# Cross-attention and an NF4 feed-forward layer on eight cores: the pieces of w3 recut, and every engine's order anew

### What does this kernel compute?

```python
# per batch: x (128, 512), context (128, 512); 32 query heads, 8 key/value heads of 128
x = x + attention(layernorm(x), context, mask)   # q, k rms-normed per head; softmax; out projection
def nf4_quant_dequant(w):                        # for w1, w2 (1376, 512) and w3 (512, 1376)
    flat = w.reshape(-1, 64)
    absmax = max(abs(flat), axis=1)
    idx = searchsorted((CODE[:-1] + CODE[1:]) * 0.5, flat / where(absmax == 0, 1, absmax))
    return (CODE[idx] * absmax).reshape(w.shape) # CODE: 16 levels from -1 to 1
h = silu(layernorm(x) @ dq1.T) * (layernorm(x) @ dq2.T)
out = x + h @ dq3.T
```

### Which lines change?

The six pieces of w3 have 15, 15, 16, 12, 16 and 12 blocks in place of 15, 15, 16, 16, 15 and 9, so that the piece in the mask lane (chunk 14) is shorter and two in the chain lane (15 and 16) are longer. The order of loads and all ticks are new. ScalarE computes 26 of the chains' terms in place of 21, and no longer normalises chunk 16; VectorE does. TensorE begins with 24 products of the identity that nothing reads. Two semaphore waits are added ahead of sums of squares. The diff, cut to the tables that differ most at the start, with all that isn't a table whole:

```diff
-W3_BLOCKS = [15, 15, 16, 16, 15, 9]
+W3_BLOCKS = [15, 15, 16, 12, 16, 12]
...
-RUN_UP = 0
+RUN_UP = 24
 TERM_STEP = [0, 1, 2, 4, 5, 8, 9]
-LOADS = [('chunk', 0), ('ctx', 0), ('first_slab', 0), ('chunk', 4), ('first_slab', 1), ('first_slab', 2), ('chunk',
-         6), ('small', 0), ('chunk', 1), ('first_slab', 3), ('chunk', 12), ('slab', 1), ('x', 0), ('slab', 2),
-         ('chunk', 13), ('chunk', 14), ('slab', 3), ('chunk', 3), ('chunk', 15), ('mask', 0), ('slab', 4), ('chunk',
-         11), ('chunk', 5), ('chunk', 16), ('slab', 5), ('chunk', 10), ('slab', 6), ('slab', 7), ('slab', 8),
-         ('chunk', 8), ('slab', 10), ('slab', 9), ('slab', 11), ('chunk', 9), ('chunk', 2), ('slab', 12), ('slab',
-         13), ('chunk', 7), ('slab', 15), ('slab', 14), ('slab', 17), ('slab', 16), ('slab', 18), ('slab', 19)]
+LOADS = [('chunk', 0), ('small', 0), ('chunk', 4), ('chunk', 1), ('ctx', 0), ('x', 0), ('first_slab', 1),
+         ('first_slab', 2), ('first_slab', 0), ('chunk', 6), ('first_slab', 3), ('slab', 1), ('chunk', 12), ('mask',
+         0), ('slab', 2), ('slab', 3), ('slab', 4), ('chunk', 3), ('slab', 5), ('chunk', 13), ('slab', 7), ('chunk',
+         5), ('slab', 6), ('chunk', 8), ('chunk', 2), ('chunk', 14), ('slab', 8), ('slab', 9), ('chunk', 10), ('slab',
+         10), ('slab', 11), ('chunk', 16), ('chunk', 9), ('slab', 12), ('slab', 13), ('slab', 14), ('chunk', 11),
+         ('slab', 15), ('chunk', 15), ('slab', 16), ('chunk', 7), ('slab', 17), ('slab', 18), ('slab', 19)]
 AT = {
-    "absmax": [0, 32, 445, 123, 9, 137, 23, 432, 232, 373, 166, 134, 41, 147, 112, 201, 468],
-    "add_mask": [[10, 21, 25, 28, 42, 44, 49, 54], [74, 77, 86, 93, 115, 120, 124, 138], [149, 159, 170, 186, 192,
...
-    "count_mask": [[7, 11, 14, 20, 22, 24, 31], [34, 39, 47, 50, 63, 79, 100], [111, 125, 139, 143, 173, 183, 188],
...
-    "key_weight": [38],
-    "norm_act": [None, None, None, None, None, None, None, None, None, None, None, None, None, None, None, None, 736],
-    "norm_dve": [4, 48, 490, 205, 19, 294, 87, 528, 305, 480, 277, 504, 119, 250, 460, 539],
-    "project_kv": [[5, 12, 33, 37], [60, 65, 70, 83], [89, 98, 102, 110], [113, 135, 150, 154]],
-    "queries": [[126, 132, 141, 145], [174, 176, 179, 182], [208, 228, 234, 237], [284, 288, 291, 295], [349, 353,
...
-    "term_act": [[None, None, None, None, 107, 128, 136], [203, 206, None, None, 230], [None, 285, None, None, 352,
-        None, 375], [413], [580, None, None, None, None, 620], [664, 668], [719, 714, None, None, None, None, 755],
-        [None, 766, None, None, 783, 785, 793]],
...
+    "absmax": [0, 14, 411, 160, 8, 231, 57, 495, 279, 381, 315, 433, 89, 195, 401, 491, 419],
+    "add_mask": [[13, 16, 22, 28, 31, 35, 38, 42], [55, 59, 64, 68, 75, 97, 100, 104], [121, 162, 168, 176, 187, 190,
...
+    "count_mask": [[9, 11, 15, 17, 25, 30, 33], [40, 44, 58, 60, 70, 73, 85], [88, 92, 124, 154, 157, 173, 183], [189,
...
+    "key_weight": [2],
+    "norm_dve": [5, 29, 487, 182, 36, 323, 71, 588, 299, 453, 353, 554, 113, 216, 616, 655, 678],
+    "project_kv": [[45, 49, 56, 72], [78, 84, 87, 91], [111, 114, 117, 126], [131, 135, 141, 145]],
+    "queries": [[148, 153, 155, 159], [184, 194, 198, 203], [218, 227, 239, 241], [303, 306, 308, 312], [348, 359,
...
+    "term_act": [[None, None, None, None, 112, 115], [None, None, None, None, None, None, 240], [270, 265, None, None,
+        293, 314], [402, 396, None, None, None, 446, 465], [None, None, None, None, 540, None, 583], [648, 638, None,
+        None, 674, 680], [None, 711, None, None, 729, 740, 745], [768, 761, None, None, 782, 784, 791]],
+    "norm_act": [],
...
@@ -818,6 +817,7 @@
 
             def square_k(n):
                 act.wait_ge(kv_ready, n + 1)
+                wait(act, k_squared, n)
                 sums_of_squares(ssq[:, n, :], kv_ps[n]).then_inc(k_squared, 1)
 
             def store_k(n):
@@ -847,6 +847,9 @@
                 act.wait_ge(q_ready, g + 1)
                 if g < 2:
                     act.wait_ge(k_rk, g + 1)
+                if g == 0:
+                    act.wait_ge(k_squared, 2)
+                wait(act, q_squared, g)
                 wait(act, q_rq, g - 1)
                 sums_of_squares(ssq[:, g % 2, :], proj_ps).then_inc(q_squared, 1)
 
```

More of the change, by code:

```diff
@@ L168 @@
-AT = {
-    "absmax": [0, 32, 445, 123, 9, 137, 23, 432, 232, 373, 166, 134, 41, 147, 112, 201, 468],
-    "add_attention": [637],
-    "add_eps_k": [52, 92],
-    "add_eps_q": [160, 200, 258, 325, 398, 454, 503, 572],
-    "add_mask": [[10, 21, 25, 28, 42, 44, 49, 54], [74, 77, 86, 93, 115, 120, 124, 138], [149, 159, 170, 186, 192,
[3 rows of a table removed]
-    "chain": [[71, 78, 99, 84, 96, None, 108, 116, None, None, 156, 151, 177, 189], [None, None, 210, 215, 185, None,
[5 rows of a table removed]
[L183 to L190, removed]
-    "count_mask": [[7, 11, 14, 20, 22, 24, 31], [34, 39, 47, 50, 63, 79, 100], [111, 125, 139, 143, 173, 183, 188],
[L192 to L200, removed]
-    "key_weight": [38],
[L202 to L208, removed]
-    "norm_act": [None, None, None, None, None, None, None, None, None, None, None, None, None, None, None, None, 736],
-    "norm_dve": [4, 48, 490, 205, 19, 294, 87, 528, 305, 480, 277, 504, 119, 250, 460, 539],
[L211 to L215, removed]
-    "project_kv": [[5, 12, 33, 37], [60, 65, 70, 83], [89, 98, 102, 110], [113, 135, 150, 154]],
-    "queries": [[126, 132, 141, 145], [174, 176, 179, 182], [208, 228, 234, 237], [284, 288, 291, 295], [349, 353,
[L218 to L234, removed]
-    "term_act": [[None, None, None, None, 107, 128, 136], [203, 206, None, None, 230], [None, 285, None, None, 352,
-        None, 375], [413], [580, None, None, None, None, 620], [664, 668], [719, 714, None, None, None, None, 755],
-        [None, 766, None, None, 783, 785, 793]],
[L238 to L247, removed]
@@ new lines @@
+AT = {
+    "absmax": [0, 14, 411, 160, 8, 231, 57, 495, 279, 381, 315, 433, 89, 195, 401, 491, 419],
+    "add_attention": [633],
+    "add_eps_k": [82, 102],
+    "add_eps_q": [169, 214, 271, 330, 384, 448, 504, 562],
+    "add_mask": [[13, 16, 22, 28, 31, 35, 38, 42], [55, 59, 64, 68, 75, 97, 100, 104], [121, 162, 168, 176, 187, 190,
[3 rows of a table added]
+    "chain": [[43, 54, 63, 83, 74, None, 99, 122, None, 129, 132, 137, 142, 152], [164, 149, 158, 210, 156, 228, 175,
[5 rows of a table added]
+    "copy_oT": [229, 280, 325, 389, 455, 509, 564, 615],
+    "copy_pT": [215, 267, 318, 370, 435, 497, 555, 605],
+    "copy_q": [167, 212, 252, 320, 373, 438, 494, 551],
+    "copy_qT": [177, 226, 284, 328, 386, 454, 511, 566],
+    "copy_v": [133, 161],
+    "count_chain": [[37, 48, 52, 65, 101, 107, 120], [134, 140, 146, 151, 179, 186, 204], [230, 233, 245, 255, 286,
+        288, 298], [309, 333, 337, 363, 415, 424, 457], [462, 481, 489, 521, 526, 556, 569], [595, 621, 630, 635, 664,
+        671, 686], [697, 703, 706, 714, 724, 733, 736], [749, 751, 754, 756, 775, 779, 786]],
+    "count_mask": [[9, 11, 15, 17, 25, 30, 33], [40, 44, 58, 60, 70, 73, 85], [88, 92, 124, 154, 157, 173, 183], [189,
+        199, 219, 222, 237, 276, 301], [342, 347, 350, 358, 368, 374, 392], [399, 406, 421, 431, 468, 471, 486], [502,
+        513, 517, 531, 559, 576, 580], [599, 601, 608, 617, 624, 627, 642], [653, 656, 667, 677, 689, 693, 701]],
+    "down": [[774, 778, 781], [783, 789, 794], [797, 800, 803], [807, 809, 810]],
+    "exp": [193, 248, 305, 355, 410, 475, 535, 589],
+    "gate_or_up": [[[669, 672, 675, 679], [685, 690, 699, 705]], [[None, None, None, None, 709, 716, 720, 732], [None,
+        None, None, None, 735, 738, 741, 744]], [[None, None, None, None, None, None, None, None, 747, 753, 755],
+        [None, None, None, None, None, None, None, None, 759, 764, 770]]],
+    "hidden": [728, 760, 776],
+    "key_weight": [2],
+    "layer_norm": [[47, 66, 103], [639, 643, 654]],
+    "mask_of_one": [10, 41, 108, 202, 331, 414, 508, 597, 666],
+    "mask_of_pair": [[12, 18, 21, 26, 32, 34, 39], [46, 51, 61, 69, 79, 80, 93], [127, 136, 147, 166, 180, 188, 192],
+        [205, 242, 254, 258, 275, 291, 311], [349, 361, 365, 378, 393, 407, 408], [425, 445, 459, 473, 479, 483, 505],
+        [533, 549, 552, 570, 575, 582, 592], [607, 614, 623, 640, 644, 646, 649], [668, 691, 694, 696, 710, 715,
+        717]],
+    "max_scores": [191, 244, 296, 351, 404, 472, 530, 585],
+    "norm_dve": [5, 29, 487, 182, 36, 323, 71, 588, 299, 453, 353, 554, 113, 216, 616, 655, 678],
+    "norm_k": [95, 116],
+    "norm_p": [206, 257, 313, 362, 423, 484, 547, 600],
+    "one_over_sum": [200, 253, 310, 360, 418, 482, 543, 596],
+    "project": [[236, 246, 256, 259], [289, 294, 297, 300], [334, 343, 344, 356], [397, 400, 403, 409], [463, 466,
+        470, 480], [514, 525, 536, 545], [568, 581, 586, 593], [619, 622, 626, 628]],
+    "project_kv": [[45, 49, 56, 72], [78, 84, 87, 91], [111, 114, 117, 126], [131, 135, 141, 145]],
```

(32 more changed lines are left out.)

### What did one profiled run look like?

How to read it: one execution, slowest core, us unless ns; L and a number is a source line. 1 busy time by engine, 2 the same in 40 slices (tenths; PEclk the granted TensorE clock), 3 DMA queues, 4 the chain that set the end, 5 groups by cost and what they waited for, 6 DMA issues and landing times.

```text
span 216.8 us, 4554 instructions; the slowest of 8 cores (211.8 to 216.8 us)
## 1 busy us (share of the span) xinstructions
PE 197.0 (91%) x1664; PEld 143.8 (66%) x1664; DVE 194.8 (90%) x343; ACT 189.5 (87%) x378; POOL 29.8 (14%) x30
## 2 busy tenths in 40 slices
PE   0099998899899989999999999899999999999994
PEld 0057673657476664866775557648766998879994
DVE  1568998969999999989989999997999999999991
ACT  8548899788799999899989899998999999996751
POOL 1000214003010310230040332502000410000000
PEclk9999999999999999999999999999999999999999
DMA  7799999965963580558634707915000000000001
GB/s 160 136 369 329 326 329 298 313 208 145 251 195 100 187 200 6 187 141 252 197 97 159 231 2 216 302 67 197 0 3 0 0 5 0 3 0 2 0 3 48
DMA packets 7029, 30.69 MB, mean 142 GB/s; under 512 B 992, under 2 KB 1632, under 8 KB 4576
## 3 DMA queue, kind: packets, MB, share of 16 engines
q1 hardware_dynamic: 7008, 30.41, 46.4%
HBM read 30.15 MB, written 0.26 MB: 140 GB/s over the span
## 4 chain that ended last, share of the span: by engine, by line
PE 62%; DMA 17%; issue 11%; DVE 6%; POOL 1%; SPq 1%; DVEq 0%; POOLq 0%
PE code_ps L529 14%; DMA slab<-in_slabs 12%; PE attn_ps L611 12%; PE proj_ps L573 7%; DMA w_nat<-in_wff 5%; PE attn_ps L682 3%; PE proj_ps L667 3%; PE code_ps L533 3%; PE s_ps L667 3%; PE turn_ps L667 3%; PE turn_ps L509 2%; PE s_ps L592 2%; PE s_ps L604 2%; PE wT_ps L653 2%; PE wT_ps L509 2%
## 5 line engine op out<-in xcount | busy, mean ns | idle before, releaser
L756 ACT ACTIVATE mask_counts<-w_nat 128x1024 int16<-128x1024 f32 x63 | 65.0, 1053 | 6.2 <-DVE masks L960 3.6
L529 PEld LDWEIGHTS code_ps<-ident_s,masks 128*128 128x128 f16 x960 | 56.9, 98 | 19.0 <-issue 16.9
L529 PE MATMUL code_ps<-ident_s,masks 128*128 128x128 f16 (+1 forms) x960 | 61.0, 219 | 0.3 <-DVE w12T L987 0.2
L767 ACT ACTIVATE chain_counts<-w_nat 128x1024 int16<-128x1024 f32 (+2 forms) x56 | 53.7, 988 | 1.9 <-DVE pos L1006 1.1
L1208 POOL TENSOR_TENSOR rq<-ssq,minus_half 128x4 f32<-128x4 f32 x10 | 19.7, 1966 | 106.7 <-DVE ssq L1075 93.0
L573 PE MATMUL proj_ps<-slab,xT 128*128 128x512 f32 x64 | 31.5, 605 | 2.4 <-DMA slab<-in_slabs 2.4
L611 PE MATMUL attn_ps<-slab,ctx_sb 128*128 128x512 f32 x64 | 31.4, 601 | 1.2 <-DMA slab<-in_slabs 1.2
L923 DVE TENSOR_REDUCE safe<-w_nat 128x16 f32<-128x1024 f32 (+2 forms) x17 | 20.0, 1176 | 11.7 <-DMA w_nat<-in_wff 11.7
L960 DVE TENSOR_SCALAR masks<-mask_counts 128x1024 int16<-128x1024 int16 x63 | 25.4, 423 | 1.4 <-PE code_ps L529 1.4
L549 PE MATMUL proj_ps<-slab,ctx_sb 128*128 128x512 f32 x16 | 9.8, 720 | 10.7 <-DMA slab<-in_slabs 10.7
L943 DVE TENSOR_TENSOR w_nat<-w_nat,rmax 128x1024 f32<-128x1024 f32 (+1 forms) x16 | 19.3, 1207 | 0.0
(11 more groups left out here) (99 smaller groups left out, 323.4 us busy)
## 6 DMA issues: line engine op xcount, KB each, us to landing
slab<-in_slabs SPq DMA_DIRECT2D x19, 1024.0 KB, 9.3
w_nat<-in_wff SPq DMA_DIRECT2D x13, 512.0 KB, 8.5
w_nat<-in_wff SPq DMA_DIRECT2D x3, 480.0 KB, 13.5
slab<-in_slabs SPq DMA_DIRECT2D x4, 256.0 KB, 10.1
w_nat<-in_wff SPq DMA_DIRECT2D x1, 288.0 KB, 15.1
ctx_sb<-in_ctxT SPq DMA_DIRECT2D x1, 256.0 KB, 4.6
x_sb<-in_x SPq DMA_DIRECT2D x1, 256.0 KB, 13.7
out<-slab SPq DMA_DIRECT2D x1, 256.0 KB, 2.0
```

The source lines that it names most:

```text
L529: mm = pe.matmul(code_bank(a, h)[:, k * P:k * P + tile_rows(c)], mask[:, at:at + P], ident_s[:, s, 0:tile_rows(c)], start=(i == 0 and k == ...
L756: act.activation(to, w, ACT.Relu, bias=bias, scale=scale).then_inc(mask_counted, 1)
L767: act.activation(chain_counts[:, n % CHAIN_RING, 0:chunk_cols(c)], chunk_ap(c), ACT.Relu, bias=bias, scale=scale)\
```

### What were the times without the change?

| | before |
|---|---|
| median of 3 executions | 219.32 us |
| fastest | 219.28 us |
| the profiled execution | 218.68 us |
| span of its slowest core | 216.8 us (cores 211.8 to 216.8 us) |
| TensorE matmul busy | 197.0 us (91%) |
| VectorE busy | 194.8 us (90%) |
| ScalarE busy | 189.5 us (87%) |
| GpSimd busy | 29.8 us (14%) |
| bytes read from HBM | 30.15 MB |

### What did the forecast say?

The prediction took TensorE as closest to binding, with its losses at the start. Minus 1.6 us, minus 2 to 4 at the start and plus 1.5 to 2.5 given back made about minus 3 us: 216.3 us, range 213.0 to 220.5.

### Did it help?

Run time went down by 3.6%.

| | before | after |
|---|---|---|
| median | 219.30 us | 211.15 us |
| profiled execution | 218.68 us | 211.18 us |
| span of the slowest core | 216.8 us (cores 211.8 to 216.8) | 209.3 us (cores 206.2 to 209.3) |
| TensorE busy | 197.0 us | 200.7 us, 7.2 of them run-up |
| VectorE busy | 194.8 us | 193.1 us |

The changed kernel takes 0.964 of the time before (95% interval 0.9615 to 0.9664), 8.2 us less.

The account below looks back on a forecast made before the run.

Parts of the forecast that it names:

- The terms as forecast: Whole kernel: minus 1.6 us, minus 2 to 4 at the start, plus 1.5 to 2.5 given back; about minus 3 us.
- TensorE's unbroken run at 160 to 180 us: Late stretch where TensorE works without a break and VectorE and ScalarE are full; read as TensorE closest to binding.
- The start: First 20 us: three chunks load before the context; second chunk some 4 us earlier, TensorE's real work about 2 us earlier.
- The run-up products: TensorE's beginning: 24 products take 3 to 5 us of idle time, cost nothing, and may bring back 1 to 2 us.
- or twice that: Price of each run-up product at the beginning: 0.11 us as in the last stage, or double.
- The pieces of w3: Mask lane: four blocks fewer save a quarter of 30 products of 0.216 us, 1.6 us of TensorE.
- given back: Where ScalarE or a late slab holds TensorE: 1.5 to 2.5 us of the gain lost again.
- a debit: ScalarE: five more terms add 4.7 us, a lost normalisation saves about 2; 2.7 us more work.
- The way to the other side: Keys and values come several microseconds later, attention ends last, full ScalarE can't catch up: some 223 us; slower chance 0.06.

### Why was the prediction wrong?

The forecast was 216.3 us, with a range down to 213.0; the kernel took 211.15. The direction was right, the size 3.0 us in place of 8.2. The terms as forecast add up to 2.6 us at their middle, which was rounded up to 3.

**The main cause.** The new order of loads and the new ticks fit each other, so that TensorE no longer runs dry behind the start. From 20 to 200 us the slowest core's TensorE idled 6.1 us before and 0.2 us after; for the median of the eight cores it was 3.3 us and 0.2. The other part is less work: after 20 us TensorE was busy 3.4 us less on the median core and 1.6 us less on the slowest. With the old pieces of w3 and without the run-up products, the new orders with the 26 terms still took 210.8 us against 219.3.

One entry shows how an order makes such waits: with the load of chunk 7 put ahead of slab 14, as the old list has it, the changed kernel took 216.8 us, 5.6 us more. That chunk may be written only once an earlier one is worked off. The single queue stood at it for 11.4 us, and what stood behind it landed late; VectorE then waited 5.2 to 6.4 us for chunk 11, which has a place of its own, and TensorE for VectorE. It isn't the list alone: the kernel before with its slabs in order and chunk 7 moved to the new place took 229.9 us, since its VectorE asks for that chunk earlier and waited 9.0 us for it. Nor is it the ticks alone: the changed kernel with the whole old list took 225.4 us. How the 8.2 us divide between list, ticks and the five terms isn't shown: the runs with one entry moved show how an order goes wrong, and none takes the waits of the kernel before away. On its slowest core 3.9 of the 6.1 us were waits for slabs and the rest waits for VectorE; on the other cores the slabs were 0.3 to 1.6 us.

**The step that failed: the sum had no term for waits in the middle.** The forecast took TensorE's unbroken run at 160 to 180 us as typical and held that what it loses lies at the start. The page had a sign of the missing term, slab transfers at 12% of the chain that ended last, and the trace had its size: TensorE was 36.5 us busy in the 40 from 20 to 60. An engine at 91% of 216.8 us that stands still for 10.7 us at its start has some 9 us more of idle time elsewhere; they were never looked for. On the slowest core 5.9 us of them came back, and 3.1 us on the median core, where the forecast had nothing; it missed by 5.2 us.

**The start.** Forecast: the second chunk some 4 us earlier, and 2 to 4 us gained. As the median of the eight cores VectorE takes up its second chunk at 12.9 us before and 9.2 after, and the first mask product moved from 13.6 to 11.05 us. So the earlier landing was right for the usual core. The slowest core got nothing of it: its VectorE waited until 9.4 us for the norm weights, which the new ticks have it read ahead of the first chunk's normalisation, and its first mask product came at 13.0 us like that of the slowest before. What the start was worth in time no run isolates: in the first 20 us TensorE did 8.7 us of real work on the median core, before and after. What did come back is the slow rate of the key projections, 1.9 us over 16. The forecast had seen it and had hoped for it from the run-up; it came from their later place, as they take 603 ns each without the run-up too.

**The run-up products.** Forecast: 3 to 5 us of idle time, free, and 1 to 2 us back. They took 7.2 us, or 0.30 us each (start us, length us, what):

```profile
1.53 7.24 PE L689 MATMUL attn_ps<-ident 128*128 128x128 f32 x48 [1.53 <-POOL ident L1241]
```

The trace has 48 matmul records for the 24 products: a float32 product is two records here, and the price of 0.11 us was read from a row that counts records. The forecast's "or twice that" covers this; what it doesn't cover is that each record took 0.15 us at the start and not 0.11. Without them the changed kernel took 209.6 us, 1.6 us less (0.956 of the time before against 0.964, and the two intervals don't touch). They were a cost where a gain was forecast.

**The pieces of w3.** Forecast: 1.6 us. TensorE's products on that piece fell from 7.5 to 5.9 us of busy time, as forecast. With the old pieces put back the kernel took 1.2 us more where there was no run-up; with the run-up it took 1.1 us more, which isn't clear of noise.

**ScalarE.** Forecast: 2.7 us more work there, and with late slabs 1.5 to 2.5 us given back. Its busy time rose by 1.9 us, but it had idled 27 us before and idles 18 now, so the longer work found room. TensorE's idle time from 20 to 200 us is 0.2 us, so nothing of a debit shows. VectorE, forecast to stay within a microsecond, did 1.7 us less. Whether the five terms moved to ScalarE help by themselves wasn't tried.

**The way to the other side** named keys and values that come later. They did come later (on the slowest cores the first key projection started at 10.7 us before and at 22.5 after), and no core waited for a slab.

### What carries over to other kernels?

- When an engine is 90% busy, account for all of its idle time by stretch before pricing a reordering; the idle time away from the start and the end is what the new order won here, 5.9 us on the slowest core.
- On one queue, a load that must wait for its place holds up loads whose place is already free (11.4 us here). Put it behind them, and move its consumer's place in the order with it: the early place of one load cost 5.6 us under the new order of use, and its late place 10 us under the old. A list of loads is judged only together with the order of those who use them.
- Products that only keep TensorE busy ahead of its work can cost more than they give: here they left gaps of up to 4.0 us behind them and the kernel was 1.6 us slower. A run-up that reaches up to the first real work wasn't tried.

### What did the runs show that I had not expected?

**The run-up let the clock fall.** TensorE busy, products and granted clock (third figure from the right) from 10 to 20 us. The slowest core of the changed kernel, whose first mask product came at 13.0 us, 4.0 us after TensorE had gone idle:

```profile
10.00:12.00 2.00, 0.00 (x0) 0.00 (x0) 2.00 (x2) 0.77 (x1) 0.00 (x0) 0.94 1.01 324
...
14.00:16.00 2.00, 2.00 (x22) 2.00 (x20) 2.00 (x9) 2.00 (x4) 0.53 (x1) 0.50 0.89 263
16.00:18.00 2.00, 2.00 (x22) 2.00 (x20) 1.79 (x4) 2.00 (x4) 0.00 (x0) 0.50 1.03 386
```

The same for core 7 of that execution, whose first mask product came at 11.1 us after 1.7 us of idle time:

```profile
14.00:16.00 2.00, 2.00 (x37) 1.89 (x35) 2.00 (x6) 2.00 (x3) 0.00 (x0) 1.00 0.96 332
```

And for the slowest core without the run-up:

```profile
14.00:16.00 2.00, 2.00 (x22) 2.00 (x21) 1.79 (x5) 1.73 (x3) 0.00 (x0) 1.00 0.99 240
16.00:18.00 2.00, 2.00 (x30) 2.00 (x29) 1.81 (x3) 0.96 (x2) 0.00 (x0) 1.00 0.94 321
```

On the first core the granted clock went to 0.50 just before 12 us, the level of 1.2 GHz, after the idle time behind the run-up, and 22 products passed in 2 us; on core 7 it stayed at 1.00, the level of 2.4 GHz, with 37. One more core fell in the same way (0.50 from 12.0 to 15.4 us). These are the two whose TensorE idled longest behind the run-up, 4.0 and 2.2 us; the other six idled 1.7 us or less at a stretch. They are also the two longest cores of the execution, 209.3 and 209.1 us against 206.2 to 208.0. The third case is the odd one: 22 products in 2 us with 1.00 in the record. So in these traces a product's own rate tells more than the granted clock in the record as long as that hasn't fallen once, and without a run-up the slow start is there too. On the six cores whose clock didn't fall the run-up did raise the rate of the first mask products, which the forecast had hoped for; it gave no shorter kernel. The Trainium skill, "TensorE: Matmul & The Clock Gate", section "What's actually happening", has the lower clock as the default, which activity lifts. By that rule the first products without a run-up are slow, and the trace agrees with 22 in 2 us at first and 30 in the stretch behind.

**What else the run-up costs is open.** On cores 0 to 3 of the changed kernel the granted clock stood at 0.81 for 15 us, between 45 and 61 or between 82 and 98 us, and on cores 6 and 7 twice for 4 to 5 us. The one core with neither this nor the fall to 0.50 took 206.2 us, as short as the cores without a run-up (205.7 to 207.4); the three with 15 us at 0.81 and no other fall took 207.7 to 208.0. The profiled execution without run-up had no 0.81. The one with run-up and old pieces had none either, but there too three cores fell to 0.50 early. Over the executions behind the medians of the two kernels without run-up (7, on 8 cores each), no core's mean granted clock was below 0.997. With run-up it was below 0.995 in 30 cases out of 32 for the changed kernel, and in 8 out of 24 with the old pieces. So lower clocks came with the run-up. That they make its whole cost isn't shown.

**A queue is blocked at its issuer.** The Trainium skill, "DMA: Bandwidth & Descriptors", section "Queues, rings and completion order", says that each DMA engine takes the descriptors of a queue in the order of the ring. The 11.4 us seen here lie one step earlier: SyncE itself stood before issuing chunk 7, with nothing behind it issued.
